# Embedding fused with the first projection, first feed-forward in pairs of tiles, row statistics moved to the stage before

**Trace summary.** One profiled execution on the slowest core, in us unless ns is written; L12 is line 12 of the kernel. 1 busy time (PEld: TensorE's weight loads), 2 busy tenths in 40 slices (PEclk: granted clock), 3 DMA queues, 4 the chain that ended last, 5 costly groups with the idle time before them and its releaser, 6 DMA issues. The chain is left out here.

```text
span 2057.1 us, 25195 instructions
## 1 busy us (share of the span) xinstructions
PE 1538.7 (75%) x8401; PEld 899.9 (44%) x8402; DVE 1355.5 (66%) x2645; ACT 960.8 (47%) x1913; POOL 250.0 (12%) x497
## 2 busy tenths in 40 slices
PE   1576254587999999679257979973898759995897
PEld 0354122333555555334044445652565325552555
DVE  3466888744898888485953246548998758755454
ACT  0363466342566666436741246631221434672564
POOL 4000200000232323100000020000000004333000
PEclk9878555697899999889678999995999878997999
DMA  2001000255132220110000000010000282601001
GB/s 55 0 6 55 0 0 0 82 178 160 52 88 81 67 83 15 48 42 0 0 0 31 0 13 1 1 43 0 0 1 1 71 209 34 95 3 42 0 0 41
DMA packets 48304, 82.21 MB, mean 40 GB/s; under 512 B 12013, under 2 KB 35310, under 8 KB 46102
## 3 DMA queue, kind: packets, MB, share of 16 engines
q1 hardware_dynamic: 46422, 77.31, 13.9%
q0 software_dynamic: 768, 2.10, 0.5%
q10 hardware_dynamic: 1008, 1.44, 0.2%
HBM read 59.30 MB, written 21.39 MB: 39 GB/s over the span
## 5 line engine op out<-in xcount | busy, mean ns | idle before, releaser
L862 ACT ACTIVATE l1a_pt<-l1a_st_ps 128x384 f32<-128x384 f32 (+1 forms) x384 | 178.8, 531 | 128.2 <-PE l1a_st_ps L767 126.4
L934 DVE TENSOR_REDUCE l1a_top<-l1a_s_ps 128x2 f32<-128x768 f32 (+3 forms) x256 | 199.5, 819 | 41.0 <-PE l1a_s_ps L747 38.7
L711 POOL TENSOR_SCALAR_AFFINE_SELECT l1a_pt<-l1a_pt 128x256 f32<-128x256 f32 x256 | 101.3, 409 | 512.4 <-ACT l1a_pt L862 512.4
L767 PE MATMUL l1a_st_ps<-l_qs,l_ks 98*128 98x512 bf16 (+3 forms) x512 | 113.7, 303 | 11.2 <-ACT l1a_pt L862 10.5
L741 PE MATMUL l1a_s_ps<-l_ks,l_qs 96*128 96x384 bf16 (+3 forms) x512 | 109.0, 317 | 16.4 <-DVE l1a_top L934 8.9
L862 ACT ACTIVATE l3a_pt<-l3a_st_ps 128x384 f32<-128x384 f32 (+1 forms) x192 | 90.2, 535 | 61.9 <-PE l3a_st_ps L767 60.5
L934 DVE TENSOR_REDUCE l3a_top<-l3a_s_ps 128x2 f32<-128x768 f32 (+3 forms) x128 | 99.8, 820 | 28.8 <-PE l3a_s_ps L747 27.4
L782 PE MATMUL l1a_o_ps<-l1a_pt,l_v 128*32 128x512 f32 (+3 forms) x1024 | 84.3, 448 | 5.1 <-DVE l1a_o L968 5.1
L1378 DVE CUSTOM_DVE_ANT_0 l2a_probs<-l2a_s_ps,bias_table 128x512 f32<-128x512 f32 (+3 forms) x128 | 56.1, 487 | 40.8 <-PE l2a_s_ps L1250 40.0
L741 PE MATMUL l3a_s_ps<-l_ks,l_qs 96*128 96x384 bf16 (+3 forms) x256 | 57.8, 332 | 25.6 <-PEq L234 23.5
L2601 PE MATMUL f_f_ps<-f_w,f_xt 128*128 128x512 f32 x128 | 64.7, 652 | 8.3 <-ACT f_xt L2547 8.3
(11 more groups left out here) (468 smaller groups left out, 3687.9 us busy)
## 6 DMA issues: line engine op xcount, KB each, us to landing
l_ks<-k SPq DMA_DIRECT2D x192, 64.0 KB, 2.3
l_qs<-q SPq DMA_DIRECT2D x192, 64.0 KB, 2.3
q<-l1p_parts SPq DMA_DIRECT2D x16, 384.0 KB, 2.8
k<-l1p_parts SPq DMA_DIRECT2D x16, 384.0 KB, 2.9
l_ks<-k SPq DMA_DIRECT2D x48, 128.0 KB, 4.7
l_qs<-q SPq DMA_DIRECT2D x48, 128.0 KB, 7.4
q<-l3p_parts SPq DMA_DIRECT2D x8, 384.0 KB, 3.9
k<-l3p_parts SPq DMA_DIRECT2D x8, 384.0 KB, 5.9
```

The costliest lines, as they stand in the source:

```text
L711: pool.affine_select(out=tiles, in_=tiles, compare_op=ALU.is_ge, fill=0.0, base=0, pattern=[[0, 2], [1, P]], channel_multiplier=-1).then_i ...
L767: ins = pe.matmul(st_ps[:, n % 3, lo:lo + (TPB - kb) * P], ks[0:ROWS + 2, at[0], at[1], kb * P:(kb + 1) * P], qs[0:ROWS + 2, at[0], at[1], ...
L862: act.activation(pt[:, p % NB, i % 2, lo:hi], st_ps[:, n % 3, 0:hi - lo], ACT.Exp).then_inc(exped, 1)
L934: ins = dve.tensor_reduce(col[:, :, qb], s_ps[:, slot:slot + 2, lo:hi], AX.X, ALU.max, negate=True)
```

**Starting point.**

| what | value |
|---|---|
| time, median of 3 | 2058.44 us |
| profiled execution: its own time / its span | 2058.87 us / 2057.1 us |
| busy over the span: TensorE / VectorE / ScalarE / GpSimd | 75% / 66% / 47% / 12% |
| `embed` | 0 to 31.0 us; gathers issued from 3.52 to 22.61 us, the multiply by the 0/1 column starts at 26.34 us |
| first projection | 31.0 to about 112 us |
| first attention | about 112 to 192 us |
| `ffn0` | 192 to 381 us; its first tile starts on VectorE at 210.82 us |
| `bn_stats` at the head of a stage | 16 x about 0.41 us, 5.3 us in all, in eight stages |

**Task.**

```
h = table[x]                                   # 0 for ids outside the table
for layer in 0..3:  h = h + attn(layernorm(h));  h = h + ffn(layernorm(h))
layernorm(x) = (x - mean(x)) / sqrt(var(x) + 1e-5)

# ffn of layer 0 (256 -> 1024 -> 256)
bitlinear(x, g, w):
    x  = x * rsqrt(mean(x*x) + 1e-8) * g
    xq = round(x * 127 / max(max|x|, 1e-5)), clipped, scaled back      # per row
    wq = round(w / mean|w|) cut to -1..1, scaled back
    return xq @ wq.T
y = bitlinear(act_scale * relu(bitlinear(x, norm1_w, w1))**2 + act_bias, norm2_w, w2)
```

**Modification.** It has three parts. (1) `front` replaces `embed` and `project_norm_rows`: the gathers signal one by one, ScalarE multiplies each tile by its 0/1 column, VectorE takes statistics and moments batch by batch, and the projection of a batch follows. The weights of `ffn0` are loaded, summed (ScalarE, and TensorE across partitions) and cut (ScalarE and VectorE) in this block too. (2) `ffn0` handles two tiles per turn, with one instruction for both where the operand allows it, with ScalarE doing one of the rounding steps, and in another order of the steps. (3) `bn_stats` of a tile is called by the stage that adds to this tile, after the addition (`collect`); the stage that normalises does only the small operations (`moments`).

```diff
+def collect(dve, stats, h, i):
+    return dve.bn_stats(stats[:, i, :], h[:, i, :])
...
-    def statistics(self, dve, h):
-        c = Chain(dve, self.chain)
-        st = self.stats
-        for i in range(NT):
...
+    def moments(self, dve, n=0, parts=1):
+        c = Chain(dve, self.chain, n * NORM_STEPS)
+        one = slice(n * NT // parts, (n + 1) * NT // parts)
+        st, mean, half, var = self.stats[:, one], self.mean[:, one], self.half[:, one], self.var[:, one]
...
+        dve.tensor_scalar(var, var, LN_EPS, None, ALU.add).then_inc(self.var_ready, 1)
+        dve.wait_ge(self.std_ready, n + 1)
+        c(dve.reciprocal(self.rstd[:, one], self.std[:, one]))
...
+                def statistics(i):
+                    dve.wait_ge(y_added, i + 1)
+                    collect(dve, stats, h, i)
...
+                    if p - 2 in output_at:
+                        statistics(output_at[p - 2])
...
+                sp.dma_start(idx[:], a["x"]).then_inc(ids_in, 16)
+                for to, src in ((cos, "rope0_cos"), (sin, "rope0_sin"), (gamma, "L0_gamma"), (wqkv, "L0_wqkv")):
+                    sp.dma_start(to[:], a[src]).then_inc(ready, 16)
+                for to, src in zip(wf, ("L0_w1", "L0_w2")):
+                    sp.dma_start(to[:], a[src].rearrange("p a b -> p (a b)")).then_inc(w_in, 16)
...
-                    pool.tensor_tensor(table[:, n], bcast(angle[:], 2, shape),
-                                       bcast(gamma[:, :, part:64:2], 1, shape), ALU.mult).then_inc(tabled, 1)
...
+                pool.wait_ge(rows_ready, 1)
+                for i in range(NT):
+                    pool.indirect_dma_start(
+                        out=h[:, i, :], out_offset=None, in_=a["L0_tok_embeddings"][:, :],
+                        in_offset=bass.IndirectOffsetOnAxis(ap=row[:, i:i + 1], axis=0)).then_inc(gathered[i], 16)
...
+                dve.tensor_copy(row[:], low[:]).then_inc(rows_ready, 1)
+                dve.wait_ge(zeroed, 4)
+                dve.tensor_copy(ident_bf[:], ident[:])
+                dve.wait_ge(ready, 64)
+                dve.tensor_scalar(gamma[:, 0:4, :], gamma[:, 0:4, :], 0.125, None, ALU.mult).then_inc(scaled, 1)
+                dve.wait_ge(scaled, 1)
+                for n, (angle, part) in enumerate(((cos, 0), (sin, 1), (sin, 0), (cos, 1))):
+                    shape = [P, TPB, 5, 32]
+                    dve.tensor_tensor(table[:, n], bcast(angle[:], 2, shape),
+                                      bcast(gamma[:, :, part:64:2], 1, shape), ALU.mult).then_inc(tabled, 1)
                 def normalise(b):
+                    for i in range(TPB * b, TPB * (b + 1)):
+                        dve.wait_ge(kept_valid, i + 1)
+                        norm.collect(dve, h, i).then_inc(counted, 1)
+                    dve.wait_ge(counted, TPB * (b + 1))
+                    norm.moments(dve, b, BATCH)
...
+                def scale_weights():
+                    dve.wait_ge(totalled, 1)
+                    dve.tensor_scalar(wback[:], x_ps[:, 0, 0:2], 1.0 / (H * D), 1e-5, ALU.mult, ALU.max).then_inc(w_scaled, 1)
+                    dve.wait_ge(w_scaled, 1)
+                    dve.reciprocal(wscale[:], wback[:]).then_inc(w_scaled, 1)
+                def cut_weights(n):
+                    dve.wait_ge(w_raised, n + 1)
+                    dve.tensor_scalar(wf[n][:], wf[n][:], -MAGIC, 1.0, ALU.add, ALU.min).then_inc(w_cut, 1)
+                    dve.wait_ge(w_cut, n + 1)
+                    dve.tensor_scalar(wq[n][:], wf[n][:], -1.0, None, ALU.max)
                 normalise(0)
                 normalise(1)
                 for b in range(BATCH):
-                    sums(b)
+                    sums_of_squares(b)
                     if b >= 1:
                         rotate(b - 1)
                     if b + 2 < BATCH:
                         normalise(b + 2)
                     to_unit(b)
+                scale_weights()
                 rotate(BATCH - 1)
+                cut_weights(0)
+                cut_weights(1)
-                norm.root(act)
+                def keep_valid(b):
+                    if b == 0:
+                        act.wait_ge(rows_ready, 1)
+                    for i in range(TPB * b, TPB * (b + 1)):
+                        act.wait_ge(gathered[i], 16)
+                        act.activation(h[:, i, :], h[:, i, :], ACT.Copy, scale=valid[:, i:i + 1]).then_inc(kept_valid, 1)
...
+                def magnitude(n):
+                    act.wait_ge(w_in, 32)
+                    if n == 1:
+                        act.wait_ge(summed, 1)
+                    act.activation(junk[:], wf[n][:], ACT.Abs, accum_out=sums[:, n:n + 1]).then_inc(summed, 1)
+                def raise_weights(n):
+                    act.wait_ge(w_scaled, 2)
+                    act.activation(wf[n][:], wf[n][:], ACT.Identity, bias=magic[:],
+                                   scale=wscale[:, n:n + 1]).then_inc(w_raised, 1)
+                keep_valid(0)
+                norm.root(act, 0, BATCH)
+                keep_valid(1)
                 take_x(0)
+                norm.root(act, 1, BATCH)
                 for b in range(BATCH):
                     keep(b)
                     if b + 1 < BATCH:
                         take_x(b + 1)
+                    if b + 2 < BATCH:
+                        keep_valid(b + 2)
+                    if b < 2:
+                        magnitude(b)
                     root(b)
+                    if b + 2 < BATCH:
+                        norm.root(act, b + 2, BATCH)
                     if b >= 1:
                         take(b - 1)
+                raise_weights(0)
+                raise_weights(1)
                 take(BATCH - 1)
...
+                pe.wait_ge(summed, 2)
+                pe.wait_ge(xt_ready, 2 * BATCH)
+                pe.matmul(x_ps[:, 0, 0:2], ones[:], sums[:], start=True, stop=True).then_inc(totalled, 1)
...
-                pool.wait_ge(summed, 2)
-                pool.partition_all_reduce(total[:], sums[:], P, RADD).then_inc(totalled, 1)
-                pool.wait_ge(w_chain, SCALED)
-                to_ternary(pool, Chain(pool, w2_chain), w2f[:], wscale[:, 1:2], w2q[:]).then_inc(cut_w2, 1)
...
-                three_tiles(dve, turn)
...
+                def front(r):
+                    c = Chain(dve, front_chain, r * FRONT)
+                    x = xn[:, r % 2]
+                    rstd = ms_rstd[:, 2 * r:2 * r + 2]
+                    if r >= 2:
+                        dve.wait_ge(xq_ready, r - 1)
+                    for t in range(2):
+                        ins = norm.tile(dve, x[:, t, :], h, 2 * r + t)
+                    c(ins)
+                    c(dve.tensor_tensor(x, x, bcast(n1[:], 1, [P, 2, D]), ALU.mult))
+                    c(dve.tensor_reduce(xtop[:], x, AX.X, ALU.max, apply_absolute_value=True))
+                    c(dve.tensor_tensor(xtop[:], xtop[:], rstd, ALU.mult))
+                    c(dve.tensor_scalar(xtop[:], xtop[:], 1e-5, None, ALU.max))
+                    if r >= 2:
+                        dve.wait_ge(relu_ready, 2 * (r - 1))
+                    dve.tensor_scalar(relu_scale[:, r % 2], xtop[:], wpart[:, 0:1], None, ALU.mult)
+                    c(dve.reciprocal(xfac[:, r % 2], xtop[:]))
+                    dve.scalar_tensor_tensor(out=xfac[:, r % 2], in0=xfac[:, r % 2], scalar=127.0, in1=rstd,
+                                             op0=ALU.mult, op1=ALU.mult).then_inc(fac_ready, 1)
+                def cut_x(r):
+                    dve.wait_ge(raised, 2 * r + 2)
+                    if r >= 1:
+                        dve.wait_ge(x_turned, r)
+                    dve.tensor_scalar(xq[:], xn[:, r % 2], -MAGIC, 127.0, ALU.add, ALU.min).then_inc(xq_ready, 1)
+                def weigh(r):
+                    c = Chain(dve, back_chain, r * BACK)
+                    dve.wait_ge(act_ready, r + 1)
+                    if r >= 1:
+                        dve.wait_ge(hq_ready, r)
+                    dve.tensor_tensor(weighed[:], act_h[:, r % 2], bcast(n2[:], 1, [P, 2, H]),
+                                      ALU.mult).then_inc(weighed_ready, 1)
+                    dve.wait_ge(weighed_ready, r + 1)
+                    c(dve.tensor_reduce(top[:], weighed[:], AX.X, ALU.max, apply_absolute_value=True))
+                def mean(r):
+                    dve.wait_ge(ss_ready, 2 * r + 2)
+                    dve.tensor_scalar(hss[:], hss[:], 1.0 / H, 1e-8, ALU.mult, ALU.add).then_inc(mean_ready, 1)
+                def cut_h(r):
+                    c = Chain(dve, back_chain, r * BACK + 1)
+                    dve.wait_ge(std_ready, r + 1)
+                    dve.reciprocal(hrstd[:], hstd[:])
+                    c(dve.scalar_tensor_tensor(out=top[:], in0=hstd[:], scalar=1e-5, in1=top[:], op0=ALU.mult, op1=ALU.max))
+                    c(dve.reciprocal(fac[:], top[:]))
```

(171 more changed lines are left out.)

348 lines of the change are left out of this document (99 added, 249 removed).

**Forecast.** Where the change acts, waiting at stage heads and VectorE, not TensorE, were taken to set the time. Front 24, ffn0 38 and other stages 20 us sum to 82, so 1976 us, 8 times in 10 between 1948 and 2004.

**Outcome.** Faster: a run takes 4.2% less time than it did.

The kernel after the change takes 1972.95 us (median of 4, 1969.36 to 1975.72), beside 2059.02 us for the kernel before on the same chip (median of 4, 2054.85 to 2060.61): a ratio of 0.958, 95% interval 0.9566 to 0.9594. That is 86.1 us less. The profiled execution took 1973.1 us, its span is 1971.3 us (before 2057.1).

The account below looks back on a forecast made before the run.

Parts of the forecast that it names:

- the front: Embedding and first projection: a signal per gather lets TensorE start at about 17 us, not 45.20; 28 us go, net 24.
- `ffn0`: First feed-forward, VectorE busy 157 of 189 us: pairs, a shorter head and no slow start, less fill and drain, net 38 us.
- the other stages: Six stages: each loses 5.3 us at its head; most adding stages hide the moved statistics, the third feed-forward does not; net 20 us.
- 4 given back: Front: statistics per batch and the weight work now done in this block cost some 4 us of the 28.
- the period of a pair: ffn0: 14.5 us VectorE and 12.6 us ScalarE give 15.4 us with some waiting, against 19.2 for two tiles; 30 us less.
- the head: Start of ffn0: 5.3 us of bn_stats and some 10 us of weight sums and cuts go.
- the slow start: ffn0: a 0.43 us VectorE instruction took 4.73 us while GpSimd cut w2; about 11 us go.
- fill and drain: ffn0: filling and emptying a pipeline of pairs takes longer, by some 15 us.
- the rounding pass: ffn0: a pair moves one rounding pass from VectorE to ScalarE, within the 14.5 and 12.6 us estimates; no separate size.
- the number of instructions: ffn0: a pair needs fewer small VectorE instructions, within the 14.5 us estimate; no separate size.
- the 16 x 0.41 us: Statistics moved into adding stages: hidden in most, which VectorE does not bind, but not in the third feed-forward, busy 190 of 215 us.
- The rival: ffn0: VectorE and ScalarE alternate, 27 us per pair, about 47 us longer, ending about 2062 us; slower overall given 0.03.

**Why the prediction was right in its sum and wrong in two of its terms.**

The prediction was 1976 us, the kernel took 1972.95 (before 2059.02). The sum of 24 us for the front (embedding and first projection), 38 for `ffn0` and 20 for the other stages, 82 in all, came out as 21 + 62 + 3 = 86. `ffn0` gave 23.5 us more than forecast and the other stages 17 less; that these two errors nearly cancel, and the total comes within 3 us, is luck.

**The main cause.** Most of the gain, about 46 of 86 us, comes from handling two tiles per turn in `ffn0`, in a loop written out in full. With one tile per turn in `ffn0` and everything else as after the change the kernel took 2019.0 us, against 1973.0 with pairs; `ffn0` took 174.5 us against 127.3. That run has the old loop with the tile's number in a register, and 12.8 us of VectorE's idle time are found only in the turns of that loop; whether they belong to single tiles or to the loop was not run. The smaller parts: the front about 21 us, and the shorter head of `ffn0`, with its weights cut earlier and GpSimd idle, about 14 us (188.8 to 174.5), with the statistics now in `ffn0`'s loop, where a single tile takes 10.3 us instead of 9.6.

**The front** was predicted at 28 us, less 4 given back. TensorE starts 25.6 us earlier (19.59 against 45.20 us), the first attention's scores 21.5 us earlier. The mechanism was right and the size close.

**`ffn0`, predicted 38 us, measured 61.5.** The step that failed is the period of a pair. It was put at 15.4 us against 19.2 for two tiles: VectorE's old durations added up to 14.5 us, with some waiting on top. It measured 12.9 us, with no waiting: 8 x (19.2 - 12.9) = 50 us instead of the 30 forecast. (The 38 us are also some 3 less than the forecast's own terms: 30 us for the period, 5.3 + 10 for the head and 11 for the slow start, less 15 for fill and drain, are 41.) Three things were not seen. First, the old durations overstate a pair. An instruction on two tiles takes less than two on one tile (the weighing 2.28 us against 2 x 1.22, the last pass 1.23 against 2 x 0.69), and independent instructions overlap: the rows of one pair add up to 13.3 us and take 12.9. Secondly, a single tile loses time in short waits: 0.27 us for ScalarE's root in each of 16 tiles, and, in the 14 turns that run as a loop, 0.64 us at the start of the turn and, where the statistics are in the loop, 0.28 us after the addition. All three are gone in the steady pairs; the last two may be the loop's, as said. Thirdly, no new waits came per pair: those between VectorE and ScalarE are found only while the pipeline fills and drains. With every two-tile instruction of VectorE split into two, in the same order, the kernel took 1980.5 us, 7.6 more: VectorE then runs 352 instructions in this stage in 134.4 us, where single tiles need 174.5 us for 351. With the rounding pass back on VectorE the kernel took 1975.7 us, which the intervals do not tell from 1973.0. So neither the number of instructions nor the rounding pass carries the pairs' gain, and these two were what the prediction had credited. What is left, and so carries most of it, is the pairs' order of steps together with the loop written out; the share of each stays open.

The other terms of `ffn0` were close. The head: predicted 5.3 + 10 us, measured 18.7 to 4.2, so 14.5 us. The slow start next to GpSimd: predicted 11 us; from the first tile's start to the first weighing it took 228.75 - 210.82 = 17.9 us before and 184.31 - 175.16 = 9.2 us with single tiles and GpSimd idle, so 8.8 us. Fill and drain: predicted 15 us longer; to the first weighing it takes 191.01 - 175.19 = 15.8 us with pairs, 6.7 more, and from the last weighing to the next stage 298.3 - 279.3 = 19.0 us against 345.5 - 333.9 = 11.6 with single tiles, 7.4 more; 14 in all.

**The other stages, predicted 20 us, measured 3.** The step that failed is that each of the six stages behind `ffn0` loses the 5.3 us of row statistics (`bn_stats`) at its head. (Six times 5.3 us, less the 16 x 0.41 us that were to come back in the third feed-forward, are 25 us, not 20.) The block did vanish, but at stages whose weights are loaded only when the stage begins, these then came last: at the third feed-forward the wait for them grew from 2.50 to 7.04 us, at the last one from 0.84 to 5.66 us, and at the second projection a wait of 3.84 us appeared; at the last projection TensorE now waits for the last load, until 1517.20 us, where it waited for VectorE before. With the statistics put back at the heads the kernel took 1974.2 us, 1.3 more, which is not told from zero. With these four stages' weights loaded earlier it took 1958.6 us with the statistics moved and 1973.1 us with them at the heads, so there moving them is worth 14.5 us. Only the four runs together show this: early weights alone, like moved statistics alone, earn about 1 us.

**The rival**, VectorE and ScalarE one after the other at 27 us per pair and 2062 us in all, did not come about (its 47 us for `ffn0` are 52 by the forecast's own terms): the period is 12.9 us, VectorE has no waits in it, and ScalarE's 94.8 us of work in this stage run beside VectorE's 104.1, in 127 us.

**What to carry to other kernels.**

Where VectorE runs a chain of tiny dependent steps, put a second, independent chain beside it before counting instructions: here a step for two tiles, as two instructions, was done in 0.21 to 0.22 us where one tile's took 0.16 to 0.22. Look also at the idle time that stands only in the turns of a loop, and ask what writing the loop out would save. Before taking work out of a stage's head, look at what else the head waits for: if its weights are loaded behind the same barrier, the work's time turns into a wait, and the two changes have to be made together. A sum that comes out right can hide two wrong terms, so compare stage by stage.

**What the runs showed of the hardware.**

A small VectorE step starts sooner when it does not wait for the one in front. VectorE's timeline in the kernel after, within one pair: the second, third and fifth step wait for the one in front, the fourth and the sixth do not.

```profile
248.95 0.16 DVE L1812 TENSOR_TENSOR f_xtop<-f_xtop,f_ms_rstd 128x2 f32<-128x2 f32 x1
249.15 0.17 DVE L1813 TENSOR_SCALAR f_xtop<-f_xtop 128x2 f32<-128x2 f32 x1
249.35 0.23 DVE L1816 TENSOR_SCALAR f_relu_scale<-f_xtop,f_wpart 128x2 f32<-128x2 f32 x1
249.49 0.16 DVE L1817 RECIPROCAL f_xfac<-f_xtop 128x2 f32<-128x2 f32 x1
249.68 0.16 DVE L1818 SCALAR_TENSOR_TENSOR f_xfac<-f_xfac,f_ms_rstd 128x2 f32<-128x2 f32 x1
249.76 0.16 DVE L1844 RECIPROCAL f_hrstd<-f_hstd 128x2 f32<-128x2 f32 x1
```

Dependent starts lie 0.19 to 0.20 us apart here, independent ones 0.14 and 0.08 us. Larger instructions overlap too: before the change 16 `bn_stats` in a row, which do not wait for each other, took 5.3 us, though one lasts 0.41 us and 16 x 0.41 is 6.6. The Trainium skill (VectorE: DVE Perf Modes, the sections "The DRAIN you can't avoid" and "Rules for kernel authors") says, from a chain of copies, that a semaphore between them costs nothing extra, and advises to cut the number of operations rather than of semaphores. For these small steps the measured starts differ and decide. With pairs and 352 instructions instead of 216 the stage lost 7 us; with single tiles and 351 instructions it lost 47, but that run also has another order and the old loop, so it does not price the waits alone.

GpSimd's passes slow some VectorE instructions and not others. GpSimd's timeline before, while it cut w2:

```profile
213.81 1.96 POOL L1629 TENSOR_SCALAR f_w2f<-f_w2f,f_wscale 128x2048 f32<-128x2048 f32 x1 [7.15 <-issue]
215.85 7.14 POOL L1630 TENSOR_SCALAR f_w2f<-f_w2f 128x2048 f32<-128x2048 f32 x1
223.07 5.38 POOL L1631 TENSOR_SCALAR f_w2q<-f_w2f 128x2048 bf16<-128x2048 f32 x1
```

VectorE's timeline before, in the same stretch:

```profile
213.71 2.21 DVE L150 TENSOR_SCALAR f_xn<-h,f_ln_mean,f_ln_rstd 128x256 f32<-128x256 f32 x1
...
220.72 0.42 DVE L1727 TENSOR_REDUCE f_top<-f_xn 128x1 f32<-128x256 f32 x1
...
223.17 5.43 DVE L1720 TENSOR_SCALAR f_xq<-f_xm 128x256 bf16<-128x256 f32 x1
```

The reduction kept its 0.42 us in the middle of GpSimd's longest pass. The two passes with one tensor input took 2.21 and 5.43 us, where they took 0.41 and 0.29 us for the tile before, and ended just behind GpSimd's (213.71 + 2.21 = 215.92 against 215.77; 228.60 against 228.45). The multiplication of two tensors took 4.73 us between them; with one tile per turn and GpSimd idle it takes 0.42 us from the first tile on. The Trainium skill (SBUF — State Buffer, the section "Who interferes with whom") describes a pair of ports that VectorE and GpSimd share as a lock, and names reductions on VectorE among what never contends. The trace agrees for the reduction and for the two passes; the multiplication of two tensors does not fit, since it ended at 215.95 + 4.73 = 220.68 us, in the middle of GpSimd's longest pass (215.85 to 222.99).
